# Dummy matmuls ahead of a projection and behind score steps in a decoder-layer kernel

## What was changed

The warm-up loop becomes a helper, `keep_warm(count)`, which runs `count` matmuls of the bfloat16 identity into the two `tbank` banks. It is called at three places: 44 matmuls ahead of the iterations, as before; 32 ahead of the first matmul of unit 1's first projection step; and 6 behind each score step that falls in an iteration below 0, which is 15 of unit 0's 16.

```diff
-WARM_UP = 44
+WARM_UP, WARM_AGAIN, WARM_SCORES = 44, 32, 6
...
+            def keep_warm(count):
+
+                for n in range(count):
+                    nc.tensor.matmul(tbank[n % 2][:, 0:P], c["identb"][:, :], c["identb"][:, :], start=True, stop=True)
+
             def project_step(u, i, bank, piece, pieces):
 
                 p = u.phase
+                if u.u == 1 and i == 0 and piece == 0:
+                    keep_warm(WARM_AGAIN)
                 g, side = p.HALF_SIDE[i]
...
-            for n in range(WARM_UP):
-                nc.tensor.matmul(tbank[n % 2][:, 0:P], c["identb"][:, :], c["identb"][:, :], start=True, stop=True)
+            keep_warm(WARM_UP)
             for t in iterations:
                 for slot in range(CHUNKS):
...
                     for u, i in due(now, lambda u: u.score_at):
                         score_step(u, i)
+                        if t < 0:
+                            keep_warm(WARM_SCORES)
```

## The program it belongs to

```python
# layer 0: grouped conv1d projections, 8 heads, causal mask
qh, kh, vh = _gconv(q, wq), _gconv(k, wk), _gconv(v, wv)
scores = einsum('bhdl,bhdm->bhlm', qh, kh) / sqrt(8) - 1e9 * mask
x = layernorm(einsum('bhlm,bhdm->blhd', softmax(scores), vh) + q.T) * gamma + beta
# layer 1: 16 heads, depth 16, d_model 256, dff 1024
out1 = layernorm(x + mha(x, x, x, look_ahead_mask))
out2 = layernorm(out1 + mha(enc, enc, out1, padding_mask))
return layernorm(out2 + relu(out2 @ w1 + b1) @ w2 + b2)
```

## Where the time went without the edit

| what | before |
|---|---|
| median of the runs | 607.96 us |
| the profiled execution's own time | 608.8 us |
| span in the profile (slowest core, core 7) | 607.0 us |
| spans of the 8 cores | 599.2 to 607.0 us |
| mean granted TensorE clock by core | 0.967 to 0.981 |
| PE (matmul) busy | 532.5 us, 88% |
| DVE (VectorE) busy | 466.8 us, 77% |
| ACT (ScalarE) busy | 398.6 us, 66% |
| POOL (GpSimd) busy | 357.0 us, 59% |

### Its profile

How to read it: one execution, slowest core, us unless ns; L and a number is a source line. 1 busy time by engine, 2 the same in 40 slices (tenths; PEclk the granted TensorE clock), 3 DMA queues, 4 the chain that set the end, 5 groups by cost and what they waited for, 6 DMA issues and landing times.

```text
span 607.0 us, 16416 instructions; the slowest of 8 cores (599.2 to 607.0 us)
## 1 busy us (share of the span) xinstructions
PE 532.5 (88%) x5812; PEld 431.8 (71%) x5812; DVE 466.8 (77%) x1775; ACT 398.6 (66%) x794; POOL 357.0 (59%) x571
## 2 busy tenths in 40 slices
PE   7698988889998898897988888878999879999996
PEld 7366866767776676675757667667878658898896
DVE  6589988898897868797798898746677765566666
ACT  4247776786786867676777766758776688746430
POOL 2427688777765857776688848647574363432112
PEclk9779999999999989898999899989999999999999
DMA  6643556445344466569769483785947743043021
GB/s 163 157 114 67 143 145 184 121 121 145 85 125 110 126 157 156 140 150 209 144 151 202 129 193 89 189 192 153 201 129 166 197 171 102 2 140 104 6 65 70
DMA packets 140009, 82.14 MB, mean 135 GB/s; under 512 B 10088, under 2 KB 139672, under 8 KB 139928
## 3 DMA queue, kind: packets, MB, share of 16 engines
q1 hardware_dynamic: 137688, 79.91, 52.2%
q10 hardware_dynamic: 2240, 1.19, 0.9%
HBM read 27.69 MB, written 14.69 MB: 70 GB/s over the span
## 4 chain that ended last, share of the span: by engine, by line
PE 47%; DVE 15%; POOL 14%; ACT 10%; issue 7%; DMA 3%; SPq 1%; ACTq 1%; POOLq 0%; DVEq 0%
PE bank L1216 7%; PE bank L1233 7%; DVE junk L1555 6%; PE bank L1160 6%; PE bank L1062 5%; PE bank L1065 5%; PE bank L1107 4%; DVE bank L1567 4%; PE bank L1142 4%; ACT probs L1346 3%; POOL yproj L1743 3%; DMA q_stack<-max_rows 2%; PE bank L1200 2%; PE bank L1088 1%; PE bank L1176 1%
## 5 line engine op out<-in xcount | busy, mean ns | idle before, releaser
L1346 ACT ACTIVATE probs<-bank 128x512 f32<-128x512 f32 x256 | 151.9, 599 | 73.3 <-DVE bank L1567 52.3
L1555 DVE CUSTOM_DVE_ANT_0 junk<-bank,mask 128x256 bf16<-128x256 f32 (+1 forms) x512 | 153.6, 350 | 20.4 <-PE bank L1107 18.8
L1779 POOL TENSOR_TENSOR rstd<-moments,minus_half 128x1 f32<-128x1 f32 x80 | 48.0, 600 | 81.7 <-DVE moments L1651 77.9
L1567 DVE TENSOR_TENSOR bank<-bank,mask0t 128x512 f32<-128x512 f32 x104 | 71.9, 692 | 10.1 <-PE bank L1142 9.7
L1160 PE MATMUL bank<-probs,vals 128*17 128x128 f32 x2048 | 70.9, 281 | 4.1 <-ACT probs L1346 3.9
L1743 POOL TENSOR_TENSOR yproj<-yproj,parts 128x512 f32<-128x512 f32 x46 | 53.4, 1160 | 28.2 <-ACT parts L1307 27.3
L1160 PEld LDWEIGHTS bank<-probs,vals 128*17 128x17 f32 x2048 | 52.1, 99 | 12.1 <-issue 5.9
L1747 POOL TENSOR_TENSOR parts<-yproj,parts 128x512 bf16<-128x512 f32 x46 | 53.4, 1162 | 11.1 <-ACT parts L1407 7.7
L1107 PE MATMUL bank<-k_stack,q_stack 96*128 96x128 bf16 (+1 forms) x512 | 45.9, 222 | 13.9 <-DVE max_parts L1555 9.6
L1142 PE MATMUL bank<-q_stack,k_stack 99*128 99x128 bf16 (+1 forms) x512 | 51.1, 224 | 5.3 <-DMA q_stack<-max_rows 3.3
L1546 DVE TENSOR_REDUCE max_parts<-bank 128x4 f32<-128x512 f32 x64 | 41.9, 684 | 17.3 <-PE bank L1107 17.3
(11 more groups left out here) (176 smaller groups left out, 1425.2 us busy)
## 6 DMA issues: line engine op xcount, KB each, us to landing
q_stack<-parts SPq DMA_DIRECT2D x134, 128.0 KB
k_stack<-parts SPq DMA_DIRECT2D x96, 128.0 KB
q_stack<-parts SPq DMA_DIRECT2D x96, 64.0 KB
rows_o<-resid SPq DMA_DIRECT2D x8, 512.0 KB, 3.1
cols_o<-y_t SPq DMA_DIRECT2D x16, 256.0 KB, 3.3
xin<-cols_o SPq DMA_DIRECT2D x16, 256.0 KB, 4.0
resid<-rows_o SPq DMA_DIRECT2D x8, 512.0 KB, 4.5
x_pad<-in_x SPq DMA_DIRECT2D x8, 256.0 KB, 3.8
```

The source lines that it names most:

```text
L1346: nc.scalar.activation(probs[:, i % RING, :], tbank[i % 2][:, :], ACT.Exp).then_inc(att_exp, 1)
L1555: ins = nc.vector.tensor_tensor_reduce(out=junk[:, i % 2, cols], in0=sbank[i % 2][:, cols], in1=mask, scale=1.0, scalar=LOWEST, op0=ALU.ad ...
L1567: nc.vector.tensor_tensor(bank, bank, mask.unsqueeze(1).to_broadcast([P, 4, P]), ALU.add).then_inc(att_masked, 1)
L1779: nc.gpsimd.tensor_tensor(r, var, c["minus_half"][:, :], ALU.pow).then_inc(rstd_done, 1)
```

## Measured

The edit saved 0.62% of the run time.

The kernel with the change takes 603.74 us (median of 7 runs, 600.67 to 605.93), against 607.96 us for the kernel before (7 runs beside it, 606.06 to 610.84). The ratio is 0.9938 with a 95% interval of 0.991 to 0.9966, so it is faster by 0.3 to 0.9%. A few executions of some kernels (2 of 35 of the kernel before, in the runs beside the experiments) took some per cent longer with a lower clock on the cores of one die: the medians given for the experiments count them, the ratios and the table of the runs leave them out.

A forecast was written before the change was run, and what follows sets the result against it. TensorE's clock, at 0.50 in parts of the opening 40 us, was taken as what the change can move: 1.2 + 0.3 + 0.8 + 0.5 = 2.8 us, about 0.2 lost, so 607.96 - 2.6 = 605.4 us, range 602.5 to 608.3.

The forecast's parts named there:

- The projections give 1.5 us, of which I count 1.2: Unit 1's 18 projection matmuls: 5.98 us against unit 0's 4.49 us; 1.5 us to gain at full clock, 1.2 us counted.
- The cap that I put on it: Unit 1's projections: only 1.2 of 1.5 us counted, as stack fills the first score needs seem to land near 21.3 us.
- The score rounds of the first half about 0.3 us: First half of the score rounds in the opening: about 0.3 us longer for the cold clock, counted as gain.
- the six dummies hidden behind VectorE: Score steps: six dummies take 0.33 us, VectorE about 0.7 us per step, so they hide while the clock holds.
- 0.8 us for the value step and 0.5 us: First value step 2.15 against 1.39 us, 0.8 us to gain; attend steps and last score step around it, about 0.5 us.
- 2.8 us off a front on which everything later hangs: Opening 40 us: projections 1.2 us plus 0.3, 0.8 and 0.5 us make the front 2.8 us shorter.
- nearly all of it to reach the end: Whole kernel: of the front's 2.8 us about 0.2 us is lost, so 2.6 us comes off the total time.
- The strongest way to a slower kernel: Scores: clock falls anyway, six dummies cost 0.66 us, a step pair 2.5 not 1.7 us; about 610 us; slower overall 0.09.

## Afterwards

### Why the prediction was right, and where its terms were off

The forecast was 605.4 us (602.5 to 608.3) for a change that keeps TensorE's clock up in the opening 40 us; the kernel went from 607.96 to 603.74 us.

The main cause: the six dummies behind each of unit 0's score steps keep TensorE at its full clock (2.4 GHz, granted 1.00) where it had run at half (1.2 GHz, 0.50) from 25 to 27 us until 35 to 41 us, by core, so that the attend and value steps that follow took 4.62 instead of 6.58 us. With those six alone the kernel took 604.46 us, 0.9937 of the time before (0.9908 to 0.9966), against 0.9938 for the whole change; with the 32 ahead of unit 1's projection alone it took 606.31 us, 0.9976 (0.9952 to 1.0). With both kinds in place but only 8 columns wide the clock fell as before and the ratio was 0.9983 (0.9957 to 1.0009), so it is the clock and not the mere number of instructions.

The Trainium skill, page "TensorE: Matmul & The Clock Gate", section "A second HAM failure mode: psum-queue depth-cycling", describes a case much like this one: a TensorE that idles briefly between groups of matmuls as it cycles through PSUM banks goes back and forth between the half and the full clock. The trace agrees: here the waits between score steps were 1.12 us at most up to the fall, and the clock fell on all eight cores. The same page, section "What's actually happening", calls the slow clock the default that activity lifts. The trace agrees where the dummies are 128 columns wide (granted clock 1.00); with dummies of 8 columns TensorE was shown busy for 3.79 of 4.00 us on core 0 while the clock stayed at 0.50, so the busy time that the profile shows did not by itself bring it back.

Point by point, with the measured values as means over the eight cores of one profiled execution each:

- "The projections give 1.5 us, of which I count 1.2." The mechanism was right and the size was read from one core. On core 7 they took 5.98 us, and 4.46 us after. But only four of the eight cores were cold there before; the others took 2.34 us for the first nine matmuls already. The mean gain up to the first score step was 0.63 us. The cap that I put on it, that the stack fills would land too late to use the whole 1.5 us, did not show: core 7's stretch went from 15.65 to 13.98 us.
- "The score rounds of the first half about 0.3 us" to be gained, the six dummies hidden behind VectorE. This step failed. The first half of the scores went from 8.12 to 8.46 us. Nor do the traces show that there was anything to gain: before the change this stretch took 8.12 to 8.13 us on all eight cores, although their mean clock between 26 and 30 us ranged from 0.50 to 0.66. And the dummies were not hidden. A step of this stage is a loop of TensorE, VectorE and back with two banks, and it already had a wait of about 0.25 us per pair on VectorE at full clock. The dummies sit in TensorE's queue ahead of the next score step and lengthen that loop; in the trace of the new kernel six of them (0.34 us) stand on the chain of waits several times. Their length is not all of it, as with six of 8 columns the stretch took 8.39 us already; why so little filler costs so much stays open. With twelve per step the first half took 10.36 us, the whole front was no shorter than before (34.01 against 33.80 us) and no gain could be measured at the end (ratio 0.9992, 0.9962 to 1.0022).
- "0.8 us for the value step and 0.5 us" for the attend steps around it. Measured were 1.96 us. The term was too small, since core 7 is one of the better off: its clock was back before the second value step (1.56 us), while on cores 0, 2, 4 and 6 that step was still cold as well (2.06 to 2.27 us).
- "2.8 us off a front on which everything later hangs", nearly all of it to reach the end. The front lost 2.46 us. That this is close to 2.8 is in part luck, since the errors in the terms had both signs and cancelled. Over all compared runs the mean core ended 3.2 us earlier (601.91 to 598.75 us), and the slowest core 4.2 us by the medians. The rest, about 1.7 us, is not in any term of mine. Part of it may be which core is slowest, as the later clock dips fall differently in each run; that was not shown. With the six dummies alone the mean core ended 3.0 us earlier while its one profiled front was only 1.3 us shorter. One profile of each kernel cannot say whether its front was a poor sample of a front that varies with the clock, or whether something later gains too; that stays open.
- The strongest way to a slower kernel, a clock that falls in spite of the dummies, did not happen: it was 1.00 on every core of the new kernel from 14 to 46 us.

### What to carry to other kernels

A stage in which TensorE works in short bursts, paced by another engine, can lose its clock without any long pause, and the bill is paid by the dense stage behind it. Filler matmuls there can be worth having, if they are wide enough (128 columns held the clock, 8 did not, and nothing between was run) and if burst plus filler stays shorter than the other engine's step. Here a score step takes 0.22 us of TensorE and about 0.69 us of VectorE: with six dummies of 128 columns (0.34 us) TensorE stays below that and the kernel gained 0.6%, with twelve (0.67 us) it does not and no gain was measured. Even six lengthened the stage itself by 0.33 us. Look at every core before sizing such a gain, since the same gap cost the clock on four cores and not on the other four.

### What the runs showed of the hardware

- The same idle gap of about 2.6 us ahead of the same matmuls dropped the clock to 0.50 on four of eight cores in the kernel before, and on six of eight in the kernel with dummies only behind the score steps.
- A dummy of 8 columns still took 29 ns (32 in 0.94 us) and one of 128 columns 61 ns (32 in 1.95 us, back to back and with the last one's way out; six on the chain in 0.34 us are 56 ns each). A sixteenth of the columns saved only half the time, and the clock fell.
- The opening 44 dummies took 4.85 us on core 7 before, 110 ns each, though the profile's windows give a granted clock of 1.00 there; the clock's records of that core begin only after them. A clock value of the first few microseconds should be checked against what a matmul takes.
